# Rank tables turned by TensorE and written in 8 packets per graph, rows padded to 2624 bytes, the order of steps redrawn

### What is the reference?

```python
h = jnp.maximum(_layernorm(x, axis=-1), 0.0)
x = x + matmul(A / clip(sum(A, axis=2), 1.0), h)            # layer 0
h = jnp.maximum(_layernorm(x, axis=-1), 0.0)                # layer 1, on h:
rank = jnp.cumsum(ni, axis=-1) - ni
rem = neigh & (sk > 1) & (rank % sk == sk - 1) & mask[:, :, None]
rem = rem | jnp.swapaxes(rem, 1, 2)
adj_d = jnp.where(rem, 0.0, adj_)
s = jnp.sort(jnp.where((adj_d > 0)[..., None], x[:, None, :, :], jnp.inf), axis=2)
...
agg = agg + w * (v_lo + frac * (v_hi - v_lo))               # taus 0.25, 0.5, 0.75
y = jax.nn.relu((x + agg) @ W1 + b1) @ W2 + b2
x = x + y * mask[..., None]
```

### Which lines change?

The places in RS are turned by TensorE from 128 x 8 to 8 x 128 in a psT bank, ScalarE copies them as int32 to a new tile RT, and the table is written from RT: 8 pieces of 512 bytes per graph where it was 1024 of 4 bytes from IDX. These three steps hang on a new step "tab" (letter `b`) that each graph has once, after "key"; it takes one more use of the psT ring, and the next graph's `place` waits until its transpose has read RS. `index` waits for the table's writing no more. A row in HBM and in VR grows from 1290 to 1312 two-byte elements (2580 to 2624 bytes). The string ORDER is another one throughout. Two semaphores of the repair path are told apart.

```diff
--- before.py
+++ after.py
@@ -26,38 +26,38 @@
 TB = 3
 
 ORDER = (
-    "nnMnMAXAMMAWARAUAUDDDUMMDDDAUADMDDUWADDDDDMDDUUUDDRMUUUUNgNAAMUWMNkMUDDSSDSAMDSSDMUDDDSSMSAWUURAAMhA"
...
+    "XnMnnUAMMMDWDDUDDAMAMAWRDDADMAUAMDADDUDDRANUUMANDDWNADDgUUUUDUAMMMkDSSSSDSSDMMUSDSDRAUMUWAUhADAMRDDl"
...
 )
 
-ROW = N + 2 * C + 2 * C + 10
+ROW = N + 2 * C + 2 * C + 32
 R_H1, R_X1, R_ND, R_NB, R_DST, R_MK, R_DUMP = (
     N, N + 2 * C, N + 4 * C, N + 4 * C + 2, N + 4 * C + 4, N + 4 * C + 6, N + 4 * C + 8)
 FEAT = R_DUMP - R_X1
@@ -207,6 +207,7 @@
             add("N", "n1", g, b, part)
         for c, kind in (("h", "hi"), ("l", "lo"), ("g", "cls"), ("k", "key")):
             add(c, kind, g, b)
+        add("b", "tab", g, b)
         for k in range(T):
             add("S", "sca", g, b, k)
         for c, kind in (("H", "hub"), ("T", "thin"), ("i", "find"), ("B", "rank"), ("r", "take")):
@@ -290,7 +291,7 @@
     for c in ORDER:
         kind, *a = strand[c][at[c]]
         at[c] += 1
-        if kind in ("cum", "pos", "turn", "key", "nvt", "nvr", "flg", "f1", "f2"):
+        if kind in ("cum", "pos", "turn", "key", "tab", "nvt", "nvr", "flg", "f1", "f2"):
             pl.use("T", kind, *a)
         elif kind == "gd" and a[2] == 0:
             pl.use("G", *a[:2])
@@ -391,6 +392,7 @@
         ST = sb("ST", [P, 6, 3 * T])
         SK = sb("SK", [P, 8, T])
         RS = sb("RS", [P, T])
+        RT = sb("RT", [T, P], I32)
         IDX = sb("IDX", [P, 2, T], I32)
         FLC = sb("FLC", [P, 2, T], F16)
         FB = sb("FB", [P, 16])
@@ -438,7 +440,7 @@
 
         o_diag, o_car, o_thin, o_cls, o_idx, o_x1, o_flag, o_coef, o_fin, o_ji, o_adr, o_zero, o_in = (
             sem(n) for n in ("o_diag", "o_car", "o_thin", "o_cls", "o_idx", "o_x1", "o_flag", "o_coef", "o_fin", "o_ji", "o_adr", "o_zero", "o_in"))
-        f_d, f_p, f_l, f_r, f_w, f_s = (sem(n) for n in ("f_d", "f_p", "f_l", "f_r", "f_w", "f_s"))
+        f_d, f_k, f_p, f_l, f_r, f_w, f_s = (sem(n) for n in ("f_d", "f_k", "f_p", "f_l", "f_r", "f_w", "f_s"))
 
         pl = plan()
         nth, bank, steps = pl.nth, pl.bank, pl.steps
@@ -533,11 +535,10 @@
                         w.wait_ge(d_out[g % 2], 256 * (g // 2))
                     e.dma_start(FR[:, (2 * g + b) % 4].bitcast(I32), rows(g, b)[:, R_X1 // 2:R_DUMP // 2].rearrange("(t p) f -> p t f", p=P)
                                 ).then_inc(d_feat[b], 16)
-                elif kind == "key":
+                elif kind == "tab":
                     g, b = a
-                    gb = 2 * g + b
-                    w.wait_ge(o_idx, gb + 1)
-                    e.dma_start(rank_d[gb].rearrange("(t p) o -> p (t o)", p=P), IDX[:, gb % 2, :], allow_slow_non_contiguous=True).then_inc(d_rt, 16)
+                    w.wait_ge(t_empty, t_use("tab", g, b) + 1)
+                    e.dma_start(rank_d[2 * g + b].rearrange("(t p) o -> t (p o)", p=P), RT[:, :]).then_inc(d_rt, 16)
                 elif kind == "hub":
                     g, b = a
                     gb = 2 * g + b
@@ -609,6 +610,10 @@
                              start=False, stop=False, skip_group_check=True)
                 e.matmul(o, CH[:, CH_REST, :], GE[:, :, 1:CLASSES + 1], start=False, stop=True,
                          skip_group_check=True).then_inc(t_full, 1)
+
+            def ranks_turned(g, b):
+                w.wait_ge(v_rank, 2 * g + b + 1)
+                e.transpose(t_free("tab", g, b)[0:T, 0:P], RS[:, :], idf).then_inc(t_full, 1)
 
             def positions_up(g, b, rt):
                 n = nth["ldr", g, b, rt]
@@ -760,6 +765,8 @@
                     ranks_up(*a)
                 elif kind == "key":
                     nodes_ahead(*a)
+                elif kind == "tab":
+                    ranks_turned(*a)
                 elif kind == "pos":
                     positions_up(*a)
                 elif kind == "turn":
@@ -862,6 +869,13 @@
                     w.wait_ge(v_rank, 2 * g + b)
                 e.activation(AHEAD[:, :, :].rearrange("p t c -> p (t c)"), t_bank(u)[:, 0:T * CLASSES], ACT.Copy
                              ).then_inc(t_empty, 1)
+
+            def rank_table(g, b):
+                u = t_use("tab", g, b)
+                w.wait_ge(t_full, u + 1)
+                if 2 * g + b:
+                    w.wait_ge(d_rt, 16 * (2 * g + b))
+                e.activation(RT[:, :], t_bank(u)[0:T, 0:P], ACT.Copy).then_inc(t_empty, 1)
 
             def high_parts(g, b):
                 w.wait_ge(v_h1, 2 * g + b + 1)
@@ -1027,9 +1041,9 @@
                         for b in range(2):
                             row = rows(g, b)[bass.ds(i, 1), :]
                             e.dma_start(raw[C * b:C * b + C, :].bitcast(I32), row[:, 0:N // 2].to_broadcast([C, N // 2])).then_inc(f_p, 16)
-                            e.dma_start(FT[C * b:C * b + C, :].bitcast(I32), row[:, R_ND // 2:ROW // 2].to_broadcast([C, 5])).then_inc(f_p, 16)
-                        e.wait_ge(f_d, 1)
-                        e.sem_clear(f_d)
+                            e.dma_start(FT[C * b:C * b + C, :].bitcast(I32), row[:, R_ND // 2:R_DUMP // 2 + 1].to_broadcast([C, 5])).then_inc(f_p, 16)
+                        e.wait_ge(f_k, 1)
+                        e.sem_clear(f_k)
                         for b, q in itertools.product(range(2), range(2)):
                             place = e.value_load(FI[C * b:C * b + 1, 3 * q:3 * q + 1], min_val=0, max_val=N - 1)
                             e.dma_start(FK[0:1, 2 * b + q:2 * b + q + 1], rank_d[2 * g + b][bass.ds(place, 1), :]).then_inc(f_r, 16)
@@ -1079,6 +1093,8 @@
                     ranked(*a)
                 elif kind == "key":
                     ahead(*a)
+                elif kind == "tab":
+                    rank_table(*a)
                 elif kind == "hi":
                     high_parts(*a)
                 elif kind == "cn":
@@ -1206,6 +1222,7 @@
                 if gb:
                     w.wait_ge(v_rank, gb)
                     w.wait_ge(o_idx, gb)
+                    w.wait_ge(t_full, t_use("tab", (gb - 1) // 2, (gb - 1) % 2) + 1)
                 e.tensor_tensor(PLACE[:, :, :], AHEAD[:, :, :], IN[:, :, :], ALU.mult).then_inc(v_in, own.up())
                 w.wait_ge(v_in, own.n)
                 e.tensor_reduce(RS[:, :], PLACE[:, :, :], AX, ALU.add).then_inc(v_rank, 1)
@@ -1380,7 +1397,7 @@
                             link(e.tensor_scalar(FB[:, 12:13], FB[:, 11:12], -float(R_DUMP + q), float(R_DUMP + q), ALU.mult, ALU.add))
                             e.tensor_tensor(FI[:, 3 * q + 1:3 * q + 2], FB[:, 10:11], FB[:, 12:13], ALU.add)
                             link(e.tensor_scalar(FI[:, 3 * q + 2:3 * q + 3], nd, FB[:, 11:12], FB[:, 12:13], ALU.mult, ALU.add))
-                        e.sem_inc(f_d, 1)
+                        e.sem_inc(f_k, 1)
                     with e.Fori(0, N // 2) as i:
                         f = e.value_load(fl_ap[:, bass.ds(i, 1)])
                         with e.If(f):
@@ -1583,7 +1600,6 @@
                 gb = 2 * g + b
                 w.wait_ge(v_rank, gb + 1)
                 if gb >= 2:
-                    w.wait_ge(d_rt, 16 * (gb - 1))
                     for t in range(T):
                         w.wait_ge(d_sca[t], 16 * (gb - 1))
                 e.tensor_copy(IDX[:, gb % 2, :], RS[:, :]).then_inc(o_idx, 1)
```

More of the change, by code:

```diff
@@ new lines @@
+    "DDADDUUDNDiDHTbDDgADNUBNXkSMnnMMDDUSUWUSUDSShMSnAAAbHASUDMMUSrDTMRBUUDMcMDDDDfiALDWDrlDFUfRMDADDAADN"
+    "DAUcFLcLFcMLLFFgFLkcNNAdMFFSSFWdSSSmccVRUUdmLLMAmeddemmmLcDdLFSddFdFmmSmUdUedAAKDmKSelUedDhMctDMDRWA"
+    "MKDKDDmFNDVdKmDNTADcDDDFXUHmdFeDNDLndieKdmLgKDbDmcdecmLLLddFmFBkFdSSSSSGmSScSGFnmdndKtFFmeUmMMcLUeAc"
+    "dcAvFHvAfbUMtrKWUmoDMDpDdDFTRimMteMAADBUMDFrtmdDApdDUUmQAMWtDpehmQWtQFDeARLDADQcFDUtFMUQALtMcLlKDDDQ"
+    "tDpFDcNQtMFQUFNJNcftLpghtkMQULcLFFFQUtAcLpDUdmdSQJtDSmdmFSSRQdAtDDttAQLMSmetDddSSFabJlVMtmcmtUetAMJU"
@@ new lines @@
+    "etdQdtASLtttdmtDRFcMDDDmVQUeQJNdmmAecQQWATDLtDdNdQDKQQNcFUKDQXmDDDpAFWdFDpDQcHigmQFcQQmEFdkenLGEmSEL"
+    "eddLLmFmndbEnddSSeSSUmFBFeMmSMmdctrUMFmdEALmSecDeKKcmdSKELcKMEDHDtTURADFidDEFFDMLtdDvmtBrEdMKvtoEAAD"
+    "eFtMmDWUUmAMtQDDDDEcFDcKdFDcmQDKLOhUAQDRDWQpetMAFKtFFLQMcgpULQUlLJMtGFLNOQFFQtQUdkUMUSmbNQQhSScSUmdJ"
+    "AQURLMJNDSAUMJdtdLtAApDDUAlXcmdpUDDtSSmttfSMfDJdDteRLDepAtMQFmtdtpDDpWtDLDDHNDgAtANmDcmtWDUtDQeNmFDF"
+    "LdmLAQtednQmadQcndnUTkmeUSSFdSQtMcbSSFFdUQVKLtLtcQtpiQQMSMMKQUVRSQmBSAdcQFmQHDEedcAFKcdMAUADFUmmderT"
@@ new lines @@
+    "dKAKmMEtWmeDddDMDKBcLdmEieDEmDDFFAFKemLDDDDFDdmKEtcADtddcFmvrDDRvUMFeELEogdmmeEdDDthmmcFEKAlNLMFtkpt"
+    "NEEpLcFMNMtFQGUUcWQAQSSDheUDLtlSDSLLMASSSQtSpDFQKFRQQUccMUHALJQtFQtUDdFFMdMMtQttmLApGmJQtDmdQcFOORtX"
+    "NpJdteQTAUWdtaDNdDtDQdemtdmcDmDDDmNDJgQbnmQWdetefAFFdmDLtLDVUeUmFDJntDQtQcdnAMtQttidkmmSKcQtdSSKtQAS"
+    "ApQMFFLpLMUcBUpfdSMQcQUSFQdmmHQEeSSdeRAAmEdtmcdFrdWLmAFdDbeDMmUEmDcEAKLLTUKKKDDmFceeLFdDEMcFiEEmDMtd"
+    "tLFEDDULMKcDBRvtDdmvmrEtdFoAFMtcDmeFcQEdtEmDQADQdFmKetUUlhFWMtMeDDFcFDFKQcDVtQMOFGNAGFQAgJFtpddkQcmQ"
```

(15 more changed lines are left out.)

### What does the profiler show before the change?

One profiled execution on the slowest core, in us unless ns is written; L12 is line 12 of the kernel. 1 busy time (PEld: TensorE's weight loads), 2 busy tenths in 40 slices (PEclk: granted clock), 3 DMA queues, 4 the chain that ended last, 5 costly groups with the idle time before them and its releaser, 6 DMA issues.

```text
span 1556.4 us, 29038 instructions
## 1 busy us (share of the span) xinstructions
PE 1153.5 (74%) x11201; PEld 841.7 (54%) x11201; DVE 1082.6 (70%) x1964; ACT 692.1 (44%) x1371; POOL 829.8 (53%) x1120
## 2 busy tenths in 40 slices
PE   5667877678788777977888698768789786367552
PEld 5556655556565555654756466645556574245330
DVE  2232676669886677777889586678777889558891
ACT  1321654454454343644366434555347445344521
POOL 0374456444674536747665654845857437630624
PEclk9866987879887798879899788899987998668665
DMA  4555637354534625352633535335342523221100
GB/s 128 164 116 187 181 96 182 93 128 141 125 100 92 197 58 140 112 161 86 145 98 89 165 108 139 113 99 169 66 148 81 166 77 54 65 72 40 31 7 14
DMA packets 141043, 172.40 MB, mean 111 GB/s; under 512 B 78784, under 2 KB 79440, under 8 KB 140880
## 3 DMA queue, kind: packets, MB, share of 16 engines
q1 hardware_dynamic: 122112, 123.07, 30.1%
q0 software_dynamic: 17408, 46.52, 10.1%
q10 hardware_dynamic: 1360, 0.74, 0.2%
HBM read 119.55 MB, written 50.74 MB: 109 GB/s over the span
## 4 chain that ended last, share of the span: by engine, by line
POOL 26%; PE 22%; DVE 16%; DMA 15%; issue 14%; ACT 5%; another core or an unknown queue 2%; ACTq 0%; POOLq 0%; SPq 0%; DVEq 0%
DMA rows<-VR,IDX 9%; PE psL L584 7%; POOL out L1655 5%; POOL rows L1613 5%; PE psG L677 4%; PE psT L595 3%; PE psG L668 2%; DMA AT<-in_adjt 2%; DVE HUB L1307 2%; DVE HUB L1308 2%; PE psM L723 2%; DVE OHB L1225 2%; PE psT L618 1%; DVE OHB L1236 1%
## 5 line engine op out<-in xcount | busy, mean ns | idle before, releaser
L584 PE MATMUL psL<-H0A,AT 128*128 128x65 f32 x2048 | 300.2, 310 | 41.1 <-DMA AT<-in_adjt 16.9
L584 PEld LDWEIGHTS psL<-H0A,AT 128*128 128x128 f32 x2048 | 287.5, 225 | 61.0 <-issue 41.4
L1307 DVE TENSOR_TENSOR HUB<-HUB 128x1472 f32<-128x1472 f32 (+6 forms) x224 | 184.2, 822 | 78.3 <-ACT HUB L991 61.9
L595 PE MATMUL psT<-UM,NEIT 128*128 128x512 f16 (+3 forms) x1024 | 187.6, 324 | 51.3 <-ACT VR L856 29.2
L677 PE MATMUL psG<-OHB,HL 128*64 128x384 f16 (+5 forms) x2048 | 196.5, 340 | 35.5 <-DVE OHB L1236 20.6
L668 PE MATMUL psG<-OHB,HL 128*64 128x256 f16 (+1 forms) x2560 | 167.7, 292 | 23.7 <-DVE OHB L1225 13.3
L1613 POOL DMA_INDIRECT rows<-VR,IDX x128 | 152.5, 1191 | 61.3 <-issue 44.7
L1308 DVE TENSOR_TENSOR HUB<-HUB 128x1472 f32<-128x1472 f32 (+6 forms) x224 | 181.9, 812 | 0.0
L856 ACT ACTIVATE VR<-psT,CF 128x512 f16<-128x512 f32 x128 | 84.7, 688 | 202.2 <-PE psT L595 103.1
L677 PEld LDWEIGHTS psG<-OHB,HL 128*64 128x64 f16 x2048 | 115.3, 119 | 101.3 <-issue 31.1
L595 PEld LDWEIGHTS psT<-UM,NEIT 128*128 128x128 f16 x1024 | 93.4, 106 | 137.3 <-issue 41.9
(11 more groups left out here) (148 smaller groups left out, 1837.5 us busy)
## 6 DMA issues: line engine op xcount, KB each, us to landing
AT<-in_adjt SPq DMA_DIRECT2D x128, 512.0 KB
RR<-rows SPq DMA_DIRECT2D x128, 288.0 KB
HB<-rows SPq DMA_DIRECT2D x16, 322.5 KB
FR<-rows SPq DMA_DIRECT2D x16, 272.0 KB, 5.1
X<-in_x SPq DMA_DIRECT2D x16, 256.0 KB
h<-VR SPq DMA_DIRECT2D x16, 256.0 KB
rows<-VR,IDX POOLq DMA_INDIRECT x128
out<-FR POOLq DMA_INDIRECT x128
```

Source lines behind the costliest of these rows:

```text
L584: m = e.matmul(ps["L"][:, 65 * t:65 * t + 65], AT[:, n % RING, kk, t * P:t * P + P], H0A[:, T * b + 2 * kp + kk, :], start=(kp == kk == t ...
L595: m = e.matmul(o[:, kk * P:COLS], half(t // 4)[:, at:at + P], UM[:, 0:COLS - kk * P], start=(kk == 0), stop=(kk == 3), skip_group_check=True)
L1307: e.tensor_tensor(b0, a0, a1, ALU.max)
```

### How fast was the old version?

| | value |
|---|---|
| median of 3 runs | 1554.11 us (1531.18 to 1566.49) |
| the profiled execution, time and span | 1558.19 us, span 1556.4 us |
| busy share PE / PEld / DVE / ACT / POOL | 74% / 54% / 70% / 44% / 53% |
| mean granted TensorE clock | 0.821 of full speed |
| DMA packets | 141043, of which 78784 under 512 B |
| DMA bytes, mean rate | 172.40 MB, 111 GB/s |
| SyncE's DMA queue (q1) | 122112 packets, 123.07 MB, 30.1% of 16 engines' span |
| GpSimd's DMA queue (q0) | 17408 packets, 46.52 MB, 10.1% |
| chain that ended last, by engine | POOL 26%, PE 22%, DVE 16%, DMA 15%, issue 14%, ACT 5% |

### Faster or slower?

New time over old: 0.942, so faster.

The changed kernel takes 1450.82 us in the median of 4 runs (1445.59 to 1463.42), against 1560.3 us for the kernel before in the runs that go with it (1531.18 to 1569.08). The ratio is 0.942, 95% interval 0.926 to 0.957: faster by 5.8%.

The account below looks back on a forecast made before the run. The prediction took no engine as full and the kernel, where the change acts, as bound by landings in the DMA queues: 1554 - 70 + 10 + a few, about 1500 us, range 1450 to 1545.

Parts of the forecast that it names:

- That the small packets hold the DMA engines and other landings wait behind them: Table write on SyncE's queue: 1024 packets of 4 bytes keep DMA engines 79 to 94% busy; adjacency lands after 11.90 us.
- Some 7 us of DMA time per graph: DMA queues at the table write: removing 1016 of 1024 packets frees some 7 us per graph, about 112 us over 16.
- What lies on the path: Part of the freed DMA time not covered by other work: 3 to 6 us per graph, 48 to 96, say 70 us.
- The new order: String ORDER: a less fitting order adds a little more loss within the case for slower; no size of its own.
- The added transpose, copy and ring use: One transpose, small copy and psT ring use per graph: each well under 1 us, together about 10 us, mostly covered.
- The padding: Rows in HBM and VR: padding adds 1.7% to the scattered bytes, costing about nothing.
- The strongest way to slower: TensorE waits in order for RS, delaying later ring uses, freed DMA time already covered: about 1595 us; slower chance 0.06.
- The clock: PE: a denser PE may get a lower clock than 0.5 to 1.0 and give some gain back; no separate size.

### Why was the prediction right, and what in it was mis-sized?

The prediction was 1500 us with a range of 1450 to 1545, and 0.74 for faster by over 2%. Measured were 1450.8 us against 1560.3 us, faster by 5.8%. The direction is right, but the gain is 109.5 us where the prediction's sum had 54, and the time lies inside the range by 0.8 us, with single runs from 1445.6 to 1463.4 us: that it fell inside is in part luck.

**The main cause.** What made the kernel before slow is its way of writing the table of places: 1024 words of 4 bytes per graph, side by side in HBM. With these writes put back alone, the changed kernel took 1530.8 us; with the order of before put back alone it took 1480.1, and with unpadded rows alone 1471.9, all on one chip where the kernel before took 1575.7. On another chip, a second table of the old kind, which nobody reads, took the changed kernel from 1463.9 to 1562.6 us, by 98.7 us. The same words, 512 bytes apart in HBM, took 1464.4 us, and written to SBUF 1457.7 us. So it is neither the number of the packets nor their size, but where the words lie. All traces fall into two groups by the time that the packets of the two main queues took per DMA engine (share times span), and the words side by side in HBM part them:

| kernel | words side by side in HBM | two queues, us |
|---|---|---|
| before | yes | 626 |
| changed, with the old table writes | yes | 635 |
| changed, with the old table writes and unpadded rows | yes | 630 |
| changed, with a second table, side by side | yes | 624 |
| changed (two traces) | no | 540, 539 |
| changed, with the order of before | no | 536 |
| changed, with unpadded rows | no | 544 |
| changed, with a second table, words 512 bytes apart | no | 555 |
| changed, with a second table, in SBUF | no | 546 |

The packet records say more than the sums. In the kernel before, 255 of 141043 packets took over 2 us, 51.7 us per engine together and up to 9.4 us each, and every one of them started 1.6 to 9.9 us after a table was issued. Nearly all are packets of adjacency tiles, of loads of rows and of scatters; none is a table's own. The three other kernels with words side by side have 124 to 171 such packets, all within 12.8 us of a table. In the six traces without words side by side there are four packets over 2 us in all: none in the changed kernel and in the runs with the second table spread or in SBUF, two each with the order of before and with unpadded rows.

**That the small packets hold the DMA engines and other landings wait behind them: right as to the landings.** The prediction read this from windows in which the DMA share was 0.94 at 40 GB/s, and from an adjacency tile that took 11.90 us to land. VectorE's wait for the adjacency, GpSimd's for HB (rows loaded again) and ScalarE's for the scatter fell from 244.7 to 97.8 us together. But the small packets do not hold the engines by themselves: a 4-byte packet of SyncE's queue took 8.2 ns in the mean, so 64 of them per engine come to 0.5 us per table. What the sums gain is in the long packets of others.

**Some 7 us of DMA time per graph: too much by 30%.** It is 5.4 us by the queues' shares (626 - 540 = 86 us over 16 tables). The 7 us were read from one stall, 8 us at 87%, in which useful packets were in flight too, and the next table's stall looked otherwise (windows of the kernel before, table issued at 672.36 us; us, then busy us and instructions of PE, PEld, DVE, ACT, POOL, then granted clock, DMA share, GB/s):

```profile
676.00:680.00 4.00, 4.00 (x34) 3.21 (x34) 3.96 (x9) 2.32 (x5) 3.27 (x3) 0.77 0.34 20
680.00:684.00 4.00, 1.34 (x17) 0.84 (x16) 2.07 (x4) 2.48 (x6) 1.30 (x1) 1.00 0.32 35
```

The rate is as low as in the first stall, at a share of 0.34 and 0.32. Of the 5.4 us, 0.5 are the small packets themselves and the rest is in the records of others: the mean scatter packet took 275 ns before and 216 ns after, at medians of 201 and 206 ns.

**What lies on the path, put at 70 us, or 60 with the added work taken off: the term that was mis-sized.** The prediction took a part of the DMA time, 48 to 96 of 112 us, since other work covers some of each stall. In the order of steps in which it was read, the new table gives 95.5 us net (1575.7 to 1480.1, with the added steps and the padding in it), and a second table of the old kind costs 98.7 us: more than the 86 us of DMA time, and not a part of it. That fits with landings that wait for their slowest packet, but this step is argued. In the new order the table writes cost 61 us (1532.5 to 1471.9 us, rows unpadded in both). There a part of it is another wait than the prediction had: the table is written late, and GpSimd waited 17.9 us for the slow table itself, for which neither the kernel before nor the changed one waits.

**The new order: no term in the sum, and named only as a small loss in the case for slower.** The new order with the old table writes and unpadded rows took 1532.5 us, 43 us less than the kernel before. ScalarE's wait for the scatter fell from 93.4 to 34.9 us with every small packet still there. In the kernel before, SyncE issued each table ahead of its graph's scatters; in the new order it stands behind most or all of them in 13 of 16 graphs. That this is where the 43 us come from is likely and was not tested, since the whole string is another one. With the new table in place the order gives little: 8 us by 1480.1 to 1471.9, the first with padded rows and the second without, or about 2% by the ratios 0.942 and 0.921 of two chips. So 43 and 95.5 us overlap and do not add up to a gain of 139 us: on that chip both together, with unpadded rows, gave 103.7 us.

**The added transpose, copy and ring use, put at 10 us, mostly covered: nothing contradicts it.** The copy takes 250 ns, 16 times, and ScalarE waited 3.8 us in all for the transposes. They were not taken out by themselves, so their price is bounded and not measured.

**The padding, put at nothing:** beside the old table writes it gave nothing (ratios 0.975 with it and 0.973 without); beside the new ones at most some 20 us, and that is open.

**The strongest way to slower,** that TensorE stands still in order for RS (the places) as GpSimd does, did not come about. GpSimd's own wait for RS stayed at 34.6 us, but the transpose stands 6 to 164 letters of the string behind the step that makes RS, and the trace lists no wait of TensorE for it.

**The clock** did not take part of the gain back, which the prediction had allowed for: the mean granted clock was 0.844 after and 0.821 before.

The Trainium skill says on its page "DMA: Bandwidth & Descriptors", in "Rules for kernel authors", that a non-contiguous last dimension becomes one descriptor per element and should be rearranged. The trace agrees as to the form: 16384 packets fewer once the table left as rows. In "Specifications" the page of the Trainium skill says that transfers below 512 B make the DMA do a read-modify-write. Being below 512 B is not by itself the cost here: 16384 writes of 4 bytes, 512 bytes apart in HBM, changed the time by 0.5 us in the medians, while the same writes side by side changed it by 98.7 us.

What stays open is where the line runs. Only neighbours (4 bytes apart, a table of 4 KB) and words 512 bytes apart (a table of 512 KB) were tried, so the runs do not tell whether words must share the same 64, 128 or more bytes, or only the same few KB. That the conflict is between DMA engines that write near one another at the same time is the obvious reading, but it was only argued: the runs changed the addresses, not which engine writes them.

### What carries over to other kernels?

A DMA of a few KB that writes single words from many partitions side by side into HBM is not free because it is small: here each cost 4 to 6 us of the kernel's time (61 and 98.7 us over 16). The price shows up in the landing of this and of other transfers, not in the records of its own packets. Look for windows in which the rate is low beside a high DMA share, for single packets of other transfers that take several us, and for a tiny DMA issued just before. Turn the words by a small transpose so that each packet is a row, or give them addresses far apart. If that can't be done, the place in the order matters: the new order, which writes most tables behind their scatters, took 43 us less with the same table writes, though how much of that is the table's place was not measured, and a late table can be waited for itself (17.9 us here).

### What did the runs show of the hardware that had not been expected?

- 4 KB in 1024 adjacent 4-byte writes took 13.26 us to land in one case, while the 4-byte packets of that queue have a median of 9 ns in their own records.
- The same number of 4-byte packets into SBUF (1457.74 us) or into HBM 512 bytes apart (1464.37 us) left the kernel at its 1463.86 us.
- The slow-down reached the packets of the other queue: GpSimd's scatter packets took 275 ns in the mean in the kernel before and 216 ns in the changed one, with medians of 201 and 206 ns. It falls on a few packets: the longest scatter packet took 7.15 us in the one and 0.66 us in the other.
